# Local layers: q, k and v products in three single passes of split matrices, the split made by GpSimd a layer ahead

### Which function is being tuned?

```python
x = ...                                   # cross-attention over 12,544 context rows, then relative attention
for i in range(6):                        # the local layers: here the change acts
    x = attn_layer(shift_tokens(x), Wqkv[i], q_scale[i], k_scale[i], Wo[i]) + x
    x = ffn_layer(shift_tokens(x), ln_g[i], ln_b[i], W1[i], b1[i], W2[i], b2[i]) + x
...                                       # biased cross-attention, feed-forward, recurrence, experts

def attn_layer(x, Wqkv, qs, ksc, Wo):
    qkv = x @ Wqkv                        # (128, 256) @ (256, 3072)
    q, k, v = jnp.split(qkv, 3, -1)       # 16 heads of 64 each
    q, k = l2norm(q) * qs, l2norm(k) * ksc
    ...                                   # rotary turns of q and k
    return local_attention(q, k, v) @ Wo  # windows of 64, softmax
```

### What was edited?

`wqkv` and `tT` are each split in two float32r matrices: the rounded value, and what is left of the number. A product of two numbers then takes three matmuls (high with high, high with low, low with high), each in one pass; low with low is left out. The split of the weights is made by GpSimd, a third at a time (q, k, v): a copy of 2,048 numbers in each partition, then a subtraction of as many. That of layer i + 1 stands in GpSimd's program behind its work on the k heads of layer i, that of layer 0 ahead of everything but the masks. VectorE splits `tT` with two copies and two subtractions. GpSimd's loop over the layers is written out.

```diff
--- before.py
+++ after.py
@@ -980,8 +980,8 @@
 def local_transformer(nc, c):
 
     with ExitStack() as ctx:
-        def sb(nm, shape):
-            return ctx.enter_context(nc.sbuf_tensor(f"loc_{nm}", shape, F32))
+        def sb(nm, shape, dt=F32):
+            return ctx.enter_context(nc.sbuf_tensor(f"loc_{nm}", shape, dt))
 
         def sem(nm):
             return c.sem(f"loc_{nm}")
@@ -994,7 +994,9 @@
         rot_all, rot = sb("rot_all", [S, 4, LD]), sb("rot", [S, 4, LD])
         shift, mask = sb("shift", [S, S]), sb("mask", [S, 4, S])
         y, two_stats = sb("y", [S, D]), sb("two_stats", [S, KT, 6])
-        tT, hT = sb("tT", [P, KT, S]), sb("hT", [P, FT, S])
+        tT, hT = [sb(f"tT{i}", [P, KT, S], F32R) for i in range(SPLIT)], sb("hT", [P, FT, S])
+        wqkv_part = [sb(f"wqkv_part{i}", [P, KT, 3 * INNER], F32R) for i in range(SPLIT)]
+        w_split = sem("wqkv_split")
         v, sq = sb("v", [S, INNER]), sb("sq", [S, 2 * INNER])
         norms = sb("norms", [S, 2 * LH])
         qk = [sb(f"qk{i}", [S, LH, LD]) for i in range(2)]
@@ -1060,7 +1062,7 @@
             def body(i):
                 def layer(w):
                     return w[bass.ds(i, 1)].rearrange("o r n -> (o r) n")
-                load_w(i, "wqkv", wqkv[:, :, :], tiled(layer(c.loc["Wqkv"])), qkv_made, 6 * i)
+                load_w(i, "wqkv", wqkv[:, :, :], tiled(layer(c.loc["Wqkv"])), w_split, 6 * i)
                 load_w(i, "wo", wo[:, :, :], tiled(layer(c.loc["Wo"])), wo_made, i)
                 load_w(i, "w1", w1[:, :, :], tiled(layer(c.loc["W1"])), h_made, 4 * i)
                 src = layer(c.loc["W2"])
@@ -1084,6 +1086,16 @@
             pool.wait_ge(made_mask, 2)
             pool.affine_select(out=mask[:, :, :], in_=mask[:, :, :], compare_op=ALU.is_ge, fill=MASKED,
                                base=WINDOW, pattern=[[0, 4], [1, S]], channel_multiplier=-1).then_inc(made_mask, 1)
+            def split_weights(i):
+                pool.wait_ge(w_in["wqkv"], 16 * i + 16)
+                if not (isinstance(i, int) and i == 0):
+                    pool.wait_ge(qkv_made, 6 * i)
+                for n in range(3):
+                    third = slice(n * INNER, (n + 1) * INNER)
+                    pool.tensor_copy(wqkv_part[0][:, :, third], wqkv[:, :, third]).then_inc(w_split, 1)
+                    pool.wait_ge(w_split, 6 * i + 2 * n + 1)
+                    pool.tensor_tensor(wqkv_part[1][:, :, third], wqkv[:, :, third], wqkv_part[0][:, :, third].bitcast(F32), ALU.subtract).then_inc(w_split, 1)
+            split_weights(0)
             pool.wait_ge(small_in, 48)
 
             def body(i):
@@ -1105,8 +1117,10 @@
                 pool.tensor_tensor(qa[:, HALF:LH, :], lent[:, :, :], rot[:, 2, :].unsqueeze(1).broadcast_to((S, HALF, LD)), ALU.mult).then_inc(lent_step, 1)
                 pool.wait_ge(lent_step, 3 * i + 3)
                 pool.tensor_tensor(qa[:, HALF:LH, :], qa[:, HALF:LH, :], qb[:, HALF:LH, :], ALU.add).then_inc(lent_rotated, 1)
+                if not (isinstance(i, int) and i == DEPTH - 1):
+                    split_weights(i + 1)
             body(0)
-            with pool.Fori(1, DEPTH) as i:
+            for i in range(1, DEPTH):
                 body(i)
 
         def stay_awake(pe, bank, n):
@@ -1127,11 +1141,12 @@
                     mm = pe.transpose(c.bank(0)[:, k * S:(k + 1) * S], y[:, k * P:(k + 1) * P], c.ident[:, :])
                 mm.then_inc(y_turned, 1)
                 place_mask(4)
-                pe.wait_ge(tT_ready, i + 1)
-                pe.wait_ge(w_in["wqkv"], 16 * i + 16)
+                pe.wait_ge(tT_ready, 2 * i + 2)
+                terms = [(k, x, w) for k in range(KT) for x, w in ((0, 0), (0, 1), (1, 0))]
                 for u, b in enumerate((0, 1, 2, 3, 6, 7)):
-                    for k in range(KT):
-                        mm = pe.matmul(c.bank(b), tT[:, k, :], wqkv[:, k, u * 512:(u + 1) * 512], start=(k == 0), stop=(k == KT - 1))
+                    pe.wait_ge(w_split, 6 * i + u // 2 * 2 + 2)
+                    for n, (k, x, w) in enumerate(terms):
+                        mm = pe.matmul(c.bank(b), tT[x][:, k, :], wqkv_part[w][:, k, u * 512:(u + 1) * 512], start=(n == 0), stop=(n == len(terms) - 1))
                     mm.then_inc(qkv_made, 1)
 
                 def turn(j):
@@ -1270,21 +1285,25 @@
 
         @block.vector
         def _(dve):
-            STEPS = 14
+            STEPS = 15
             first = Chain(dve, steps)
-            first(dve.memset(tT[:, 1, 0:1], 0.0))
+            for x in range(SPLIT):
+                first(dve.memset(tT[x][:, 1, 0:1].bitcast(F32), 0.0))
             dve.wait_ge(made_mask, 3)
             norm0.vector(dve, 0, c.x[:, :], y[:, :])
             dve.wait_ge(norm0.out, 1)
             dve.sem_inc(y_ready, 1)
 
             def body(i):
-                chain = Chain(dve, steps, STEPS * i + 1)
+                chain = Chain(dve, steps, STEPS * i + 2)
                 dve.wait_ge(y_turned, i + 1)
 
-                dve.tensor_copy(tT[:, 0, :], c.bank(0)[:, 0:S]).then_inc(steps, 1)
-                chain.n += 1
-                dve.tensor_copy(tT[:, 1, 1:S], c.bank(0)[:, S:2 * S - 1]).then_inc(tT_ready, 1)
+                dve.tensor_copy(tT[0][:, 0, :], c.bank(0)[:, 0:S]).then_inc(steps, 1)
+                dve.tensor_copy(tT[0][:, 1, 1:S], c.bank(0)[:, S:2 * S - 1]).then_inc(steps, 1)
+                chain.n += 2
+                dve.wait_ge(steps, STEPS * i + 2 + chain.n)
+                dve.tensor_tensor(tT[1][:, 0, :], c.bank(0)[:, 0:S], tT[0][:, 0, :].bitcast(F32), ALU.subtract).then_inc(tT_ready, 1)
+                dve.tensor_tensor(tT[1][:, 1, 1:S], c.bank(0)[:, S:2 * S - 1], tT[0][:, 1, 1:S].bitcast(F32), ALU.subtract).then_inc(tT_ready, 1)
 
                 def norm_sum(j):
                     dve.wait_ge(squared, 3 * i + 2 * j + 1)
```

### What does the profiler show before the change?

How to read it: one execution, slowest core, us unless ns; L and a number is a source line. 1 busy time by engine, 2 the same in 40 slices (tenths; PEclk the granted TensorE clock), 3 DMA queues, 4 the chain that set the end, 5 groups by cost and what they waited for, 6 DMA issues and landing times. The chain is left out here.

```text
span 1555.3 us, 31535 instructions
## 1 busy us (share of the span) xinstructions
PE 1314.6 (85%) x11977; PEld 928.6 (60%) x11977; DVE 932.2 (60%) x1897; ACT 846.1 (54%) x1555; POOL 112.1 (7%) x153
## 2 busy tenths in 40 slices
PE   6999971899999963489999995599999999995478
PEld 6887860355555423366566665277777777774467
DVE  5342422899989606366555662588888888872510
ACT  4454530278877851144334542188888888883232
POOL 2000002000000001211110110100000000000100
PEclk9999995599999985599999997599999999997789
DMA  3999995404040010443424215788999999912175
GB/s 114 303 296 308 285 265 121 73 2 66 20 85 2 1 38 5 150 154 137 162 81 161 108 54 231 319 327 332 360 336 360 336 353 338 351 66 72 41 245 193
DMA packets 96055, 281.98 MB, mean 181 GB/s; under 512 B 9532, under 2 KB 65216, under 8 KB 91584
## 3 DMA queue, kind: packets, MB, share of 16 engines
q1 hardware_dynamic: 95936, 280.34, 53.4%
HBM read 232.01 MB, written 48.30 MB: 180 GB/s over the span
## 5 line engine op out<-in xcount | busy, mean ns | idle before, releaser
L678 DVE TENSOR_REDUCE gqa_chunk_max<-banks 128x1 f32<-128x1024 f32 (+1 forms) x208 | 237.5, 1161 | 62.9 <-PE banks L583 58.5
L668 ACT ACTIVATE gqa_probT<-banks 128x512 f32<-128x512 f32 (+1 forms) x400 | 213.9, 587 | 98.4 <-PE banks L610 97.9
L2078 ACT ACTIVATE biased_scores<-biased_scores,biased_neg_max 128x896 f32<-128x896 f32 x224 | 234.3, 1047 | 24.3 <-DVE biased_neg_max L2115 24.3
L2109 DVE CUSTOM_DVE_ANT_0 biased_scores<-banks,biased_scores 128x896 f32<-128x896 f32 x224 | 243.3, 1089 | 0.3 <-issue 0.3
L2030 PE MATMUL banks<-ident,biased_scores 128*128 128x128 f32 x1568 | 221.9, 282 | 0.2
L2030 PEld LDWEIGHTS banks<-ident,biased_scores 128*128 128x128 f32 x1568 | 168.5, 141 | 56.8 <-issue 52.1
L2085 ACT COPY biased_probT<-banks 128x512 f32<-128x512 f32 x224 | 131.5, 587 | 63.9 <-PE banks L2030 63.8
L583 PE MATMUL banks<-gqa_keys,gqa_qa 48*128 48x512 f32 (+1 forms) x416 | 111.3, 534 | 46.2 <-POOL gqa_v L564 33.3
L2044 PE MATMUL banks<-biased_probT,biased_v 128*32 128x128 f32 x3136 | 142.7, 280 | 0.0
L2122 DVE COPY biased_probT<-banks 128x384 f32<-128x384 f32 x224 | 123.9, 553 | 15.7 <-PE banks L2030 15.7
L627 PE MATMUL banks<-gqa_probT,gqa_v 128*32 128x256 f32 x1568 | 130.8, 400 | 0.4 <-ACT gqa_kept L659 0.2
(11 more groups left out here) (325 smaller groups left out, 1692.1 us busy)
## 6 DMA issues: line engine op xcount, KB each, us to landing
biased_scores<-in_bias SPq DMA_DIRECT2D x112, 896.0 KB, 6.6
keys_scratch<-keys_out SPq DMA_DIRECT2D x140, 224.0 KB, 3.9
biased_keys<-keys_scratch SPq DMA_DIRECT2D x16, 1568.0 KB, 9.2
loc_wqkv<-in_loc_Wqkv SPq DMA_DIRECT2D x6, 3072.0 KB, 10.2
moe_w<-in_moe_W SPq DMA_DIRECT2D x16, 1024.0 KB, 6.5
values_scratch<-vals_out SPq DMA_DIRECT2D x7, 2240.0 KB, 10.2
ctx_tile<-in_ctxT SPq DMA_DIRECT2D x14, 896.0 KB, 6.7
biased_v_raw<-values_scratch SPq DMA_DIRECT2D x16, 784.0 KB, 8.3
```

The source lines that it names most:

```text
L668: act.activation(probT[n % PT][:, :, :].rearrange("p b s -> p (b s)")[:, 0:wide], c.bank(4 + n % RING)[:, 0:wide], ACT.Exp).then_inc(exped, 1)
L678: dve.tensor_reduce(chunk_max[h % 2][:, r, ch:ch + 1], pair[slot["scan", i] % 2][:, :, 0:width(ch)], AX_XY, ALU.max).then_inc(a_maxed, 1)
L2078: act.activation(region(e), region(e), ACT.Exp, bias=neg_max[h % 2][:, 0:1]).then_inc(exped, 1)
L2109: dve.tensor_tensor_reduce(part, c.ps[:, first:first + 2, 0:HALF_RUN], part, 1.0, LOWEST, ALU.add, ALU.max, unit_max[h % 2][:, n:n + 1]).t ...
```

### What were the times without the change?

| | |
|---|---|
| median of 3 runs | 1568.4 us (1556.01 to 1585.13) |
| the profiled execution's own time | 1557.12 us |
| its span | 1555.3 us |
| TensorE busy in the span | 1314.6 us (85%) |
| VectorE busy | 932.2 us (60%) |
| ScalarE busy | 846.1 us (54%) |
| GpSimd busy | 112.1 us (7%) |
| one local layer, 712 to 762 us: TensorE, VectorE, ScalarE, GpSimd busy | 46.33, 28.20, 20.80, 6.46 us of 50 |
| granted TensorE clock, layer 0 (658 to 712 us), then layer 1 (712 to 762 us) | 0.93, 1.00 |

### What was expected?

VectorE's chain, more than TensorE's product, was taken to set a local layer's end. Layer 0's 18 us plus 50 us in five layers, less some 5, on 1568.4 us gave about 1630 us, range 1588 to 1675.

### Faster or slower?

Change in run time: +6.3%.

The changed kernel takes 1662.9 us (median of 4 runs, 1652.6 to 1665.9) against 1564.9 us for the kernel before (now of 4 runs): a ratio of 1.0634, interval 1.0554 to 1.0715, slower by about 98 us. The profiled execution took 1660.03 us, its span is 1658.1 us.

A forecast was written before the change was run, and what follows sets the result against it.

The forecast's parts named there:

- GpSimd's long instructions hold VectorE: Layers 0 to 4: VectorE's operations on SBUF operands each wait for the running GpSimd instruction; the split costs about 20 us.
- The loss per layer: Layers 0 to 4: part of the split's 20 us is hidden, leaving 10 us a layer, 50 in five layers.
- The 16 scale steps: Local layers: these VectorE operations, with k scaling and norms, were each to wait for the running GpSimd instruction.
- Layer 0 starts 18 us later: Layer 0: rotary constants come behind the whole split, so VectorE starts some 18 us later.
- The product gains 0 to 2 us a layer: Local layers: product falls from 10.5 to some 8.5 us, about 0.6 us on the path; gain 0 to 2 us.
- some 5 us taken off the sum: Whole kernel: some 5 us subtracted from the added 18 + 50 us.
- The total: Whole kernel: about 1630 us against 1568.4, range 1588 to 1675; slower by over 2% given 0.80.
- The way to "not slower": VectorE slips between GpSimd's instructions with little delay, leaving about 1576 us; within 2% given 0.17, over 2% faster 0.03.

### Why was the prediction right in its mechanism, and where its sizes were off?

The main cause of the loss is that many of VectorE's operations on SBUF operands (the k scaling, the bound on the norms, the scale of q, the product of the maxima) wait for whichever GpSimd instruction is running: four groups of them grew from 17.2 to 84.4 us. With GpSimd's split alone added to the old kernel, and read by nothing, the time rose from 1561 to 1643 us; with the split of layers 1 to 5 left out of the new kernel it fell from 1663 to 1588 us; with the same split in pieces of an eighth it was 1613 us. Most of the rest is layer 0's start behind the first split and the tables, 17 us.

- *GpSimd's long instructions hold VectorE* (foreseen from two pairs in the trace of the kernel before, one of whose two operations ended at 722.21 and 722.18 us). Right, and shown three ways. In layer 1 an operation on 16 numbers per partition lasted 3.51 us and ended 0.03 us after GpSimd's subtraction. The Trainium skill, SBUF — State Buffer, section "Who interferes with whom", says that VectorE and GpSimd share a pair of ports by an exclusive lock, held for a whole instruction, that a VectorE instruction with two SBUF inputs or in a two-port mode contends for it, and that a reduction does not. By that rule the trace agrees: the k scaling, with two SBUF inputs, took 3.05 us on average in place of 0.69, and reductions kept their 1.2 us beside a running GpSimd instruction.
- *The loss per layer was estimated at 10 us in layers 0 to 4, 50 in all.* This is the step that was mis-sized. It measured 12.4 us in layer 0 (90.0 less the 77.6 us without the splits for layers 1 to 5) and, against the kernel before, 16.3, 14.8, 16.0 and 14.9 us in layers 1 to 4: 74.4 us in all. The split added alone to the old kernel cost 74.8 us. Longer operations account for 13.4 us a layer by the groups. In layers 1 to 4 the softmax steps behind them (from the last product of the maxima to the last scale step, 6.3 us before) took 1.8 to 3.1 us longer as well: TensorE had idled behind the held VectorE (5.92 us in layer 1) and was granted 0.50 of full speed behind that (775.0 to 781.8 us). Too much of the split was taken to be hidden. In fact the k scaling, the norms, the scale of q and the maxima stand in line on one chain, and five of the six GpSimd instructions in layer 1 held one of them.
- *The 16 scale steps were named among the held operations.* Not so in this kernel: they stayed at 276 ns, because the split was over when they began (773.8 us in layer 1, first scale step at 775.7). They are held when the split runs later: 486 ns with the split in pieces, and 6.43 us for a pair with the tables made first. The scale of q and the product of the maxima, which the prediction did not name, were held in their place, 1.3 and 3.1 us a layer.
- *Layer 0 starts 18 us later, behind the split and the tables.* The size was right: 17.0 us, from the kernel with the first split alone. But moving the tables does not win it back. With them made first VectorE began 10 us sooner and layer 0 ended 3.6 us sooner: the last third of the first split held the sum of the k heads (3.12 us), and the split for layer 1 then ran beside the scale steps, 16.1 us in place of 4.4.
- *The product gains 0 to 2 us a layer, some 5 us taken off the sum.* It gained none, the low end of that. The product fell from 10.5 to 8.5 us as estimated, but VectorE starts when q is there, 4.2 us after its first copy of tT in place of 4.35, and that is all that reaches the path. Without the splits, layers 1 to 3 were 1.6 to 1.8 us longer than before, because TensorE, done sooner, idled 3.35 us ahead of its transposes of k (1.76 before) and was then granted 0.50 of full speed. In layers 1 and 3 that fell on these transposes (1.94 against 1.07 us), in layer 2 on the matmuls behind them. With the gap filled by unused matmuls layers 1 to 3 took 47.8 to 48.1 us, against 47.7.
- *The total, 1630 us in a range of 1588 to 1675.* The sum lacked about 24 us in layers 0 to 4 and the 5 us of gain that did not come, against 1662.9 us measured; layer 5, which holds no split, also took 2.8 us longer, with a granted clock of 0.93 in place of 1.00. With layer 0's 17.0 us this makes the 94.2 us by which the local layers grew. The way to "not slower", VectorE slipping through between GpSimd's instructions, did not happen: with instructions of 1.9 to 4.8 us there are six openings in 20 us.

### What carries over to other kernels?

Work for an idle GpSimd is not free when VectorE sits on the critical path: look for VectorE operations with two SBUF inputs, or with one and a scalar (TENSOR_SCALAR), that will run beside it, and count each as waiting for the end of GpSimd's instruction. If the work must stay there, cut it into short instructions (an eighth of the size won back some 50 of 98 us here), or place it where VectorE reads PSUM or reduces, which was not held here (0.69 us for a copy, 1.2 for a reduction); no run tried such a placement. And a faster product gains only what its first consumer can use: here 2 us off TensorE in each layer gave nothing.

### What did the runs show of the hardware?

- A GpSimd subtraction of 2,048 float32 numbers per partition takes 4.5 us and a cast to float32r 1.89 us, where VectorE does not hold them. The Trainium skill, GPSIMD Engine Reference, section "Elementwise — side-by-side cycle accounting", gives 4,497 ns for a float32 addition of two inputs of that size; the trace agrees, with a subtraction. Cut into pieces of 256, 0.73 and 0.40 us each (medians), the same work takes 9.0 us a third in place of 6.4.
- With the splits for layers 1 to 5 left out, TensorE idled 3.35 us ahead of its transposes of k in each of layers 1 to 4. In layer 1 they took 1.94 us at a granted clock of 0.50 (1.2 GHz), in layer 4 1.07 us at 1.00 (2.4 GHz), and in layer 2 1.07 us with the clock at 0.51 just behind them. What sets the layers apart is not shown by these runs; that filling the gap brings all four to 1.06 us, with a granted clock of 1.00, is.
- In float32 a product of 512 columns costs two records of 0.44 us (10.52 us for 24); in float32r one of 0.235 us (8.47 us for 36). The three float32r passes of a split product thus take 0.71 us against 0.88 us, a fifth less, for a split that must be paid elsewhere.
